# Feed-forward weights narrowed to bf16 from DRAM to DRAM during the attention stage

## What was changed

In the attention stage GpSimd issues three DMAs from DRAM to DRAM, behind its constants, that write a bf16 copy of each feed-forward weight, and it waits for them at the end of that stage. In the feed-forward stage the sync queue loads the bf16 copies, each put between the smaller constants; GpSimd no longer issues the weight loads.

```diff
@@ pass_attention: GpSimd, after the memsets, before the loop over rounds
+            for dst, src in narrowed:
+                nc.gpsimd.dma_start(dst, src).then_inc(narrow_out, 16)
             pool.wait_ge(consts_ready, UPI + 6)
             for r in range(-LEAD, ROUNDS + LAG + 2):
...
                     divide(divide_at[r])
+            pool.wait_ge(narrow_out, len(narrowed) * 16)
@@ pass_ffn: sync
             sp.dma_start(inv[:, 0, :], inv_gate).then_inc(inv_in[0], 16)
+            sp.dma_start(w_in_up[0][:], w_gate.rearrange("(c p) f -> p c f", p=P)).then_inc(w_in[0], 16)
             sp.dma_start(inv[:, 1, :], inv_up).then_inc(inv_in[1], 16)
+            sp.dma_start(w_in_up[1][:], w_up.rearrange("(c p) f -> p c f", p=P)).then_inc(w_in[1], 16)
             for dst, src in ((ws[:, 0, :], s_gate), (ws[:, 1, :], s_up), (inv_i[:], inv_inter), (ws_d[:], s_down)):
                 sp.dma_start(dst, src).then_inc(consts_in, 16)
+            sp.dma_start(wd[:], w_down.rearrange("(c p) d -> p c d", p=P)).then_inc(w_in[2], 16)
@@ pass_ffn: GpSimd
             load(0)
             load(1)
-            nc.gpsimd.dma_start(w_in_up[0][:], w_gate.rearrange("(c p) f -> p c f", p=P)).then_inc(w_in[0], 16)
             identity(nc, pool, ident[:], ident_zero, ident_ready)
             smooth(0, 0)
-            nc.gpsimd.dma_start(w_in_up[1][:], w_up.rearrange("(c p) f -> p c f", p=P)).then_inc(w_in[1], 16)
             smooth(0, 1)
-            nc.gpsimd.dma_start(wd[:], w_down.rearrange("(c p) d -> p c d", p=P)).then_inc(w_in[2], 16)
             load(2)
@@ build
+    ffn_b = [dram("ffn_gate_b", (D, FF), BF16), dram("ffn_up_b", (D, FF), BF16), dram("ffn_down_b", (FF, D), BF16)]
...
-            pass_ffn(nc, sem, h2, ins["ffn_gate"], ins["ffn_up"], ins["ffn_down"], ins["ffn_inv_gate"],
+            pass_ffn(nc, sem, h2, *ffn_b, ins["ffn_inv_gate"],
```

More of the change, by code:

```diff
@@ L1139, in _, with pass_attention @@
             step(PAIRS - 1, more=False)
-def pass_attention(nc, sem, q_t, k_t, v_in, attn_t, sums_d, recip_d):
+def pass_attention(nc, sem, q_t, k_t, v_in, attn_t, sums_d, recip_d, narrowed):
     GH = P // HD
@@ L1198, in pass_attention @@
         zeroed, consts_ready = sem("c_zeroed"), sem("c_consts_ready")
+        narrow_out = sem("c_narrow_out")
         qkv_in = [sem(f"c_qkv_in{i}") for i in range(SLOTS)]
@@ L2781, in build @@
         with semaphores(nc) as sem:
-            pass_attention(nc, sem, q_t, k_t, v, attn_t, sums_d, recip_d)
+            pass_attention(nc, sem, q_t, k_t, v, attn_t, sums_d, recip_d,
+                           list(zip(ffn_b, (ins["ffn_gate"], ins["ffn_up"], ins["ffn_down"]))))
     hs1, y2_t = dram("hs1", (TOK, D)), dram("y2_t", (2 * H, TOK))
```

## The program it belongs to

```python
x = _layernorm(x + _L0_attn_ref(x))
x = _layernorm(x + _L0_xattn_ref(x, ...))           # attention (16 heads of 32), then MLP
x = _layernorm(x + _L0_ffn_ref(x, ...))

# _L0_ffn_ref: H = 2048, I = 1024; the weights are whole numbers from -127 to 127 held in f32
def _dynamic_quant(x, inv_smooth):
    xs = x.astype(jnp.float32) * inv_smooth
    scale = jnp.maximum(jnp.max(jnp.abs(xs), axis=-1, keepdims=True) / 127, 1e-08)
    return jnp.clip(jnp.round(xs / scale), -127, 127), scale
qg, sg = _dynamic_quant(x_bf16, inv_gate)
qu, su = _dynamic_quant(x_bf16, inv_up)
gate_out = (qg @ w_gate.T) * sg * s_wgate
up_out = (qu @ w_up.T) * su * s_wup
inter = clip(silu(gate_out) * up_out, -10, 10).astype(bf16)
qi, si = _dynamic_quant(inter, inv_inter)
out = (qi @ w_down.T) * si * s_wdown
```

## The kernel as it stood

| | before |
|---|---|
| time, median of 3 runs | 2996.88 us (2994.38 to 3000.11) |
| profiled execution, own time | 3003.36 us |
| its span | 3001.6 us |
| TensorE busy | 2462.3 us (82%) |
| VectorE, ScalarE, GpSimd busy | 50%, 38%, 34% |
| granted TensorE clock, mean | 0.904 of full speed |
| DMA queues, share of 16 engines | sync and other hardware queues 22.7%, software 7.6% |

### Its profile

The page is one execution under the profiler, slowest core; times in us unless marked ns, Lnnn a source line. Parts: engine busy times, 40 slices in busy tenths (PEclk is TensorE's granted clock), DMA queues, the critical chain, the costliest instruction groups (busy, mean ns, idle before and its releaser), DMA issues. The chain is left out here.

```text
span 3001.6 us, 37584 instructions
## 1 busy us (share of the span) xinstructions
PE 2462.3 (82%) x13568; PEld 1385.5 (46%) x13568; DVE 1492.3 (50%) x2685; ACT 1141.5 (38%) x1810; POOL 1016.6 (34%) x687
## 2 busy tenths in 40 slices
PE   6999958888789999756776799999999930499997
PEld 4666635555444444334444344444444410245553
DVE  2555433424345555377776000544445476177775
ACT  1222213444324444335566101332333331367773
POOL 7655300000124545454453000221212224256651
PEclk9999978999979999877777799999999965699998
DMA  5334232122112110224432701113121124935444
GB/s 196 139 114 163 85 145 74 65 85 87 53 60 59 52 59 30 98 77 136 141 105 98 270 0 42 56 70 112 42 84 65 61 102 167 179 79 118 109 110 113
DMA packets 101469, 292.92 MB, mean 98 GB/s; under 512 B 13729, under 2 KB 47009, under 8 KB 78414
## 3 DMA queue, kind: packets, MB, share of 16 engines
q1 hardware_dynamic: 89134, 245.98, 22.7%
q0 software_dynamic: 12192, 45.09, 7.6%
HBM read 219.38 MB, written 92.64 MB: 104 GB/s over the span
## 5 line engine op out<-in xcount | busy, mean ns | idle before, releaser
L1712 POOL TENSOR_TENSOR e_drive<-e_od,e_coef 128x1536 f32<-128x1536 f32 x16 | 69.3, 4329 | 688.6 <-DVE e_coef L1693 688.6
L2229 PE MATMUL e_out_ps<-e_wo,e_mt 128*128 128x512 f32 x512 | 263.2, 596 | 0.0
L2309 DVE TENSOR_TENSOR e_mt<-e_up_ps,e_silu 128x512 f32<-128x512 f32 x64 | 44.3, 692 | 420.6 <-PE e_up_ps L2216 330.7
L2208 PE MATMUL e_gate_ps<-e_y,e_wg 128*128 (+1 forms) x512 | 234.7, 602 | 21.0 <-DMA e_wu<-in_mlp_up 20.7
L1480 ACT ACTIVATE c_p<-c_s_ps 128x1024 f32<-128x1024 f32 (+1 forms) x160 | 150.2, 939 | 237.3 <-PE c_s_ps L1434 235.4
L2216 PE MATMUL e_up_ps<-e_y,e_wu 128*128 (+1 forms) x512 | 230.3, 592 | 1.3 <-DVE e_mt L2309 1.3
L1369 POOL TENSOR_TENSOR c_pair<-c_p 128x1024 f32<-128x1024 f32 (+1 forms) x80 | 153.5, 1919 | 163.0 <-ACT c_p L1480 143.9
L2263 ACT ACTIVATE e_silu<-e_gate_ps 128x512 f32<-128x512 f32 x64 | 38.2, 597 | 435.3 <-PE e_gate_ps L2208 435.0
L376 PE MATMUL a_fw<-a_xt,a_dft 128*128 128x256 f32 x768 | 172.7, 386 | 13.1 <-ACT a_sq L447 12.4
L1508 DVE CUSTOM_DVE_ANT_0 c_junk<-c_row_ps,c_mask 128x128 bf16<-128x128 f32 (+3 forms) x256 | 115.0, 487 | 118.6 <-PE c_row_ps L1406 118.5
L924 PE MATMUL b_pj<-b_wq,b_yt 128*128 128x512 f32 x384 | 170.5, 601 | 1.5 <-ACT b_yt L979 1.5
(11 more groups left out here) (256 smaller groups left out, 5075.4 us busy)
## 6 DMA issues: line engine op xcount, KB each, us to landing
a_xf<-in_x_twice SPq DMA_DIRECT2D x16, 1024.0 KB, 6.0
a_xl<-in_x_twice SPq DMA_DIRECT2D x16, 1024.0 KB, 7.9
h<-a_xn SPq DMA_DIRECT2D x16, 1024.0 KB, 10.2
b_x<-h SPq DMA_DIRECT2D x16, 1024.0 KB, 6.8
d_hs<-h SPq DMA_DIRECT2D x16, 1024.0 KB, 6.5
hs<-d_hs SPq DMA_DIRECT2D x16, 1024.0 KB, 7.5
e_hs<-hs SPq DMA_DIRECT2D x16, 1024.0 KB, 4.8
e_res<-h SPq DMA_DIRECT2D x16, 1024.0 KB, 4.8
```

The costliest lines, as they stand in the source:

```text
L1712: self.nc.gpsimd.tensor_tensor(out, od, coef, ALU.mult).then_inc(self.drive_ready, 1)
L2208: last = nc.tensor.matmul(gate_ps[:], wg[:, c, m * P:(m + 1) * P], y_slot(g)[:, 0, c, :], start=(c == 0), stop=(c == HC - 1))
L2229: nc.tensor.matmul(out_ps[r][:], lhs, wo[:, m, 0:H], start=(m == 0), stop=(m == MC - 1))
```

## Expected

The prediction took the DMA engines to bound the start of the feed-forward stage, with TensorE the limit behind it. 2996.9 us minus 38 gained there plus 5 lost in attention gave 2964 us, range 2946 to 2984.

## On the chip

The kernel now needs 0.54% less time.

| | before | after |
|---|---|---|
| time, median of 6 runs each | 2996.78 us (2991.17 to 3000.11) | 2980.51 us (2976.95 to 2984.20) |
| ratio after / before | | 0.9946, 95% interval 0.9933 to 0.9959 |
| profiled execution, own time | 3003.36 us | 2978.69 us |
| its span | 3001.6 us | 2976.9 us |
| granted TensorE clock, mean | 0.904 | 0.906 |

What follows compares the result with a forecast made beforehand.

Steps and rivals of the forecast that it cites:

- What bounds the start of the feed-forward stage: Feed-forward start: full DMA engines at 234 GB/s delay token tile 2; the product ending tile 0 comes 41 us earlier, 38 taken.
- The estimate of 360 GB/s: Feed-forward loads: bf16 weights without narrowing were to arrive at 360 GB/s against 221, about 7.8 MB in 22 us.
- The second smoothing: Feed-forward start: it waits for the first weights and token tiles and starts at about 2551 us instead of 2544.85.
- The two causes: Feed-forward weight loads: half the bytes without narrowing, and another queue; forecast together, with no separate sizes.
- the price in the attention stage: First 77 us of attention: narrowing fits beside a 0.19 DMA share in 55 to 70 us, but meets other loads; 5 us.
- reciprocals' round trips: Attention stage: transfers the narrowing would meet, along with the first q, k and v loads, within the 5 us price.
- The way to the other side: Attention stands still for the whole narrowing, 55 us, giving 3014 us; chance of a slower kernel overall 0.05.

Runs made afterwards that it cites:

- the narrowing alone: The changed kernel's early narrowing in attention, but the feed-forward stage reads the f32 weights as before, so the copies go unused; 3016.36 us, ratio 1.0064 to the kernel before.

## Afterwards

### Why the prediction was wrong in its price and right in its gain

The prediction gave 2964 us with a range of 2946 to 2984; measured were 2980.51. The time lies near the upper end of the range, which its width gives and not the price put into the sum; the saving of 16.3 us is half of the 33 forecast. The main cause: the narrowing, issued at the head of the attention stage, held back loads of that stage, above all v of item 1, the second of its eight items, and this cost 20.6 us of the 35.9 that the feed-forward stage gained.

- **What bounds the start of the feed-forward stage**: that full DMA engines, which narrow 24 MB of f32 in the queue of the token tiles, hold VectorE's first product back, was right. With the copies loaded from the sync queue the product came 53.4 us into the stage instead of 92.9, 39.5 earlier; 41 were forecast (from 2581 us for the product, where the steps named add up to 2579.5) and 38 taken for the end. With narrowing in attention in both kernels, the new loads were worth 35.9 us.
- **The estimate of 360 GB/s** for loads without narrowing was near: 352 GB/s at a DMA share of 1.02. The second smoothing started 23.6 us into the stage, against 21.6 forecast: as forecast, its row waits behind the 4 MB gate weight in the sync queue (it landed 22.6 us after its issue, 9.4 before the change).
- **The two causes weren't parted in the forecast.** With the copies loaded from GpSimd's queue at the old places the kernel took 2988.7 us and the product came at 66.1 us: of the gain, 27.6 us come from half the bytes without narrowing and 8.2 from the other queue (of the product's 39.4 us, 26.7 and 12.7).
- **The step that failed is the price in the attention stage.** The prediction put: a DMA share of 0.19 over 77 us leaves room, "but they meet the first q, k and v loads and the reciprocals' round trips: I take 5 us". Measured were 20.6 us. That the narrowing fits into 55 to 70 us was right (its third DMA landed 63.6 us after its issue); the loads that it meets were named, but the 5 us were worked out from nothing that the profile showed. The mean share hid that in the kernel before the engines are full from 824 to 836 us, up to a share of 1.03 in a window of 4 us, and idle from 840 us on, and the narrowing was issued at 826.65 us. TensorE waited 14.2 us for item 1 in the profile after (16.1 in the run with the narrowing alone), because its v, issued 2 us ahead of the narrowing, landed only with the narrowing's end, 67.6 us after its issue, where in the kernel before no load of v took more than 9.6. With the narrowing alone the attention stage took 448.8 us, against 430.2 with the narrowing issued behind those loads, and in both the clock rose at about 855 us. Of these 18.6 us, 16.1 were the wait; the other 2.5 fit the clock, which fell to 1.2 GHz during the wait and stayed there for some 5 us of the work behind it. Why another 2 us of the 20.6 lie outside the stage stays open; the stages between attention and feed-forward, which none of the runs changes, took from 1266.5 to 1270.4 us in the seven profiles.
- **Not a general slowing of attention**: with the narrowing issued about 20 us later, on engines just as full, the wait is gone and the kernel takes 2959.9 us. No load ran beside the narrowing there. **Not bandwidth, but the length of the narrowing's records**: with the copies' rows padded apart, so that records are 2.4 KB instead of 29 KB, the same bytes may start as early as in the change and the kernel takes 2958.1 us. In both kernels the engines took one record of either queue in turn (381 to 382 with long records, 891 to 887 with short ones), so that behind long records the sync queue had 1.9% of the engines and behind short ones 30.9%.
- **The reciprocals' round trips**, the second thing that the price named, played no part: the first of them was issued at 927.3 us, when the narrowing had landed, and TensorE's only new wait in the stage was that for item 1.
- **The way to the other side**, attention standing still for the whole narrowing, 55 us, which would have given 3014 us, did not happen: item 0 was in its place already and carried the engines to 878 us.
- **The two profiles alone would have misled.** Their spans differ by 24.7 us, the medians by 16.3, and they show 13.1 us of price in attention where the runs give 18.6: the profiled execution of before took 3003.36 us, 6.6 above its median, and its attention stage 435.8 us where the runs without the wait took 430.1 to 432.2; its clock rose from 1.2 to 2.4 GHz some 14 us later than in the run with the narrowing alone, where TensorE has the same work up to there.

### What to carry to other kernels

Room in a stage's mean DMA share is not room at its start: look at which loads are in flight when a bulk DMA is issued, and issue it behind the landing of those that an engine needs next (here worth 20.6 us, with no other load due until the bulk DMA was done). Beside loads of many small records, a bulk copy should be cut into short records; padding the rows of the target so that they don't merge did as much as the later issue (2958.1 and 2959.9 us). And price a move in two sums, the gain where work leaves and the wait where it arrives, each by the loads that it stands beside.

### What the runs showed of the hardware that was not expected

- Two DMA queues on the same engines share by records and not by bytes. Between 835 and 888 us of the changed kernel 381 records of the narrowing, of 30 KB, and 382 of the sync queue, of 0.6 KB, went through, one for one, and took 100.1% and 1.9% of the engines. With the narrowing cut into short records it was 891 to 887 in 12 us, and 79.8% to 30.9%.
- A DMA that narrows moves little more than half of what a plain one does, counted in what it writes. Issued behind the first loads, the narrowing wrote its 12.58 MB in 60.6 us, 208 GB/s; the feed-forward loads with narrowing ran at 234 GB/s, constants among them, and without at 352.
- Short records did not slow the narrowing itself. With 2.4 KB in the mean it wrote 5.74 MB from 860 to 887 us, where it had the engines to itself, and with long ones, issued late, 9.37 MB from 856 to 900 us: 213 GB/s both. It landed 70.5 us after its issue instead of 63.6, having moved at 152 GB/s beside the loads from 835 to 847 us.
- The clock's rise at the start of attention is not the same in each execution: 1.2 GHz to about 855 us in the run with the narrowing alone, 860 in the changed kernel and 869 in the profile of before, with TensorE at work from 829 to 832 us on. Where the stage had no wait for item 1, its time follows this: 435.8 us with the rise some 46 us after the stage's start (before), 432.2 with 39 (padded copies), 430.2 with 32 (late narrowing).
